# Value products for two units at a time in two context attentions of a gated cross-attention stack

## The chip, the cores and the metric

The kernel runs on one core of a Trainium2 chip. The metric is the device time of one execution in microseconds (us), as the median of several executions; lower is better. The profile is one further execution of the same program, recorded by the hardware profiler. Its engines are PE (TensorE, with its weight loads listed apart as PEld), DVE (VectorE), ACT (ScalarE), POOL (GpSimd) and SP (SyncE).

## The reference

The model is a stack of four gated blocks over `x` of shape 4 x 512 x 128 (4 batches of 512 tokens). Each block adds a cross-attention and a feed-forward stage, both scaled by a gate. Two of the eight stages are attentions of the 512 tokens of a batch over a context of 77 tokens, with 16 heads of 8 numbers each:

```python
# stage L1 (with ctx as memory and as kv), and stage L3 (own keys and values, biases, and a mask)
qh = (q @ w_q).reshape(B, L, 16, 8).transpose(0, 2, 1, 3)
attn_score = einsum('bhid,bjd->bhij', qh, k) / sqrt(8)      # L3: + mask * -9e10
attn_prob  = softmax(attn_score, axis=-1)
out        = einsum('bhij,bjd->bhid', attn_prob, v)         # then @ w_concat, gated, added to x
```

The reference of L1 concatenates the context with itself; as both halves are the same, softmax over one half gives the same result, and the kernel computes over the 77 tokens once.

## The kernel before

All eight stages run one after another in blocks; a stage ends before the next one begins. The two attentions over the context are both built by the function `context_attention` (names beginning with `l1x` and `l3x` in the profile). After the projections, its second block is the one that the change touches.

There the work is cut into **units**. A unit is 128 tokens (queries) and 4 heads: its scores are a 128 x 308 tile, 4 heads by 77 context tokens. With 4 batches, 4 groups of 4 heads and 4 tiles of 128 tokens there are 64 units in an attention. Four units with the same batch and head group make a group of 512 tokens; two groups make a **turn** of 8 units (`U`), and 8 turns make the attention. The first and the last turn are written out, the six between them are a loop.

A unit `u` passes through these steps, each on the engine that is named:

- *Scores* (L1058, PE): one product of the placed queries with the keys, 308 columns, into one of four PSUM banks. Float32 products show as two matmul records each.
- *Shift* (DVE): in `l1x` a row maximum (L1145) and a subtraction (L1154); in `l3x` first an addition of the mask (L1137), then maximum and subtraction.
- *Exponentials* (L1106, ACT), 128 x 308.
- *Turn* (L1066, PE): four transposes of 128 x 77 into one PSUM bank, 77 x 512. Two banks alternate by unit.
- *Copy* (L1112, ACT): that bank into `probsT`, 77 x 512, one of two places.
- *Sums* (L1077, PE): the value products. For each of the 4 heads one matmul with 32 stationary columns (8 values, and ones whose product is the sum of the exponentials) and 128 moving columns. Each of the four goes to its own 32 columns of the array (`tile_position=(0, r * 32)`), so that the four can run beside each other. The results of the 4 units of a group lie beside each other in one PSUM bank, `O(j)`.
- *Out* (L1017, DVE in `l1x`, ACT in `l3x`): after every fourth unit that bank into `outT`, 128 x 512.

GpSimd writes the placed queries (L1038) and placed values (L1040) of each group ahead of its use. After the attention, `divide_heads` (from L1185) divides by the sums, and `project` multiplies by the output weights.

What sets the order is the written order on each engine and semaphores between engines; there is no scheduler. PE's order in a turn is in `body` at L1084: turn of unit `u`, scores of unit `u + 4`, sums of unit `u - 1`. ACT does the exponentials of `u + 1`, then the copy of `u`. The sums wait for the copy, the copy waits for the sums that last read its place in `probsT` (L1111), a turn waits for the copy that last read its PSUM bank.

Of the kernel before, what the change touches and what calls it, by code (L numbers as in the profile page):

```python
# [19 lines left out]
P = 128  # L20
B = 4
SEQ = 512
NT = SEQ // P
CTX = 77
# [857 lines left out]
def context_attention(k, name, wq, wk, wv, wo, gate, shared_values, q_bias=None, k_bias=None, v_bias=None, o_bias=None,  # L882
# [17 lines left out]
    with ExitStack() as ctx:  # L900
        def sb(n, shape, dt=F32):
            return k.sb(f"{name}_{n}", shape, dt, ctx)
# [1 line left out]
        qT, kT, keys = sb("qT", [P, B * SEQ]), sb("kT", [P, B, CTX]), sb("keys", [P, B, H, CTX])  # L904
        values = sb("values", [CTX, N, R, D])
        q_place, v_place = sb("q_place", [P, GT, SEQ]), sb("v_place", [CTX, GT, R, 32])
        shifted, probs, probsT = sb("shifted", [P, 4, R, CTX]), sb("probs", [P, PLACES, R, CTX]), sb("probsT", [CTX, 2, R * P])
        neg_max, outT = sb("neg_max", [P, 4, R]), sb("outT", [P, N, SEQ])
        masked = sb("masked", [P, B * NT, CTX]) if mask is not None else None
        heads_out, heads_outT = k.XN, XNT  # L910
# [101 lines left out]
                step(turn + 1, u - U)  # L1012

        def copy_out(eng, copy, turn, j):
            hold(eng, summed, U + turn * U + (j + 1) * NT)
            out = outT[:, bass.ds(turn * GT + j, 1), :].rearrange("p o n -> p (o n)")
            copy(out, O(j)).then_inc(out_copied, 1)  # L1017

# [8 lines left out]
        with nc.Block(no_gpsimd_drain=True) as block:  # L1027
            @block.gpsimd
            def _(pool):


                pool.sem_inc(scored, U)
                pool.sem_inc(summed, U)
                with pool.Fori(0, TURNS) as turn:
                    for j in range(GT):

                        hold(pool, scored, turn * U + (j + 1) * NT)
                        nc.gpsimd.tensor_copy(q_place[:, j, :], qT[:, bass.ds(turn * GT // G * SEQ, SEQ)]).then_inc(placed, 1)  # L1038
                        hold(pool, summed, turn * U + (j + 1) * NT)
                        nc.gpsimd.tensor_copy(v_place[:, j, :, 0:D],  # L1040
                                              values[:, bass.ds(turn * GT + j, 1)].rearrange("s o r d -> s (o r) d")).then_inc(placed, 1)

            @block.tensor
            def _(pe):

                pe.sem_inc(shift_ready, 4)
                pe.sem_inc(copied, 2)
                pe.sem_inc(out_copied, GT)

                def scores(turn, u):  # L1050
                    j, i = u // NT, u % NT
                    if i == 0:

                        hold(pe, placed, (turn * GT + j) * 2 + 1)

                    hold(pe, shift_ready, turn * U + u + 1)
                    mine = keys[:].rearrange("p b h s -> p (b h s)")[:, bass.ds((turn * GT + j) * (R * CTX), R * CTX)]
                    nc.tensor.matmul(ps[:, u % 4, 0:R * CTX], q_place[:, j, i * P:(i + 1) * P],  # L1058
                                     mine, start=True, stop=True).then_inc(scored, 1)

                def turn_probs(turn, u):
                    hold(pe, expd, 4 + turn * U + u + 1)

                    hold(pe, copied, turn * U + u + 1)
                    for r in range(R):
                        ins = nc.tensor.transpose(PT(u)[:, r * P:(r + 1) * P], probs[:, u % PLACES, r, :], k.ident[:])  # L1066
                    ins.then_inc(turned, 1)

                def sums(turn, u):
                    j, i = u // NT, u % NT  # L1070
                    hold(pe, copied, 2 + turn * U + u + 1)
                    if i == 0:

                        hold(pe, placed, (turn * GT + j) * 2 + 2)
                        hold(pe, out_copied, turn * GT + j + 1)
                    for r in range(R):
                        ins = nc.tensor.matmul(O(j)[r * 32:(r + 1) * 32, i * P:(i + 1) * P], v_place[:, j, r, :],  # L1077
                                               probsT[:, u % 2, r * P:(r + 1) * P], start=True, stop=True, tile_position=(0, r * 32))
                    ins.then_inc(summed, 1)

                for u in range(AHEAD):
                    scores(0, u)

                def body(turn, first, last):  # L1084
                    for u in range(U):
                        turn_probs(turn, u)
                        ahead(scores, turn, u + AHEAD, last)
                        if u >= 1:
                            sums(turn, u - 1)
                        elif not first:  # L1090
                            sums(turn - 1, U - 1)
                    if last:
                        sums(turn, U - 1)

                turns(pe, body)

            @block.scalar
            def _(act):

                act.sem_inc(turned, PLACES)  # L1100

                def exponentials(turn, u):
                    hold(act, shift_ready, 4 + turn * U + u + 1)

                    hold(act, turned, turn * U + u + 1)
                    nc.scalar.activation(probs[:, u % PLACES], shifted[:, u % 4], ACT.Exp).then_inc(expd, 1)  # L1106

                def copy_probs(turn, u):
                    hold(act, turned, PLACES + turn * U + u + 1)

                    hold(act, summed, U - 2 + turn * U + u + 1)  # L1111
                    nc.scalar.copy(probsT[:, u % 2, :], PT(u)).then_inc(copied, 1)  # L1112

                exponentials(0, 0)

                def body(turn, first, last):
                    for u in range(U):
                        ahead(exponentials, turn, u + 1, last)
                        copy_probs(turn, u)
                        if mask is not None:  # L1120
                            copies_out(act, nc.scalar.copy, turn, u, first, last)

                turns(act, body)

            @block.vector
            def _(dve):

                dve.sem_inc(expd, 4)

                def add_mask(turn, u):  # L1130
                    n = turn * U + u
                    hold(dve, scored, U + n + 1)

                    hold(dve, expd, n + 1)

                    tile = masked[:].rearrange("p (b i) s -> p b i s", b=B)[:, bass.ds(turn * GT // G, 1), u % NT, :]
                    nc.vector.tensor_tensor(shifted[:, u % 4], S(u), tile.broadcast_to([P, R, CTX]), ALU.add).then_inc(mask_added, 1)  # L1137

                def row_max(turn, u):
                    n = turn * U + u  # L1140
                    if mask is None:
                        hold(dve, scored, U + n + 1)
                    else:
                        hold(dve, mask_added, n + 1)
                    nc.vector.tensor_reduce(neg_max[:, u % 4], S(u) if mask is None else shifted[:, u % 4], AX.X, ALU.max,  # L1145
                                            negate=True).then_inc(maxed, 1)

                def shift(turn, u):
                    n = turn * U + u
                    hold(dve, maxed, n + 1)  # L1150

                    hold(dve, expd, n + 1)
                    mine, m = shifted[:, u % 4], neg_max[:, u % 4]
                    nc.vector.tensor_tensor(mine, S(u) if mask is None else mine, m.unsqueeze(2).broadcast_to([P, R, CTX]),  # L1154
                                            ALU.add).then_inc(shift_ready, 1)


                def body(turn, first, last):
                    for u in range(U):
                        if mask is None:  # L1160
                            ahead(row_max, turn, u + 3, last)
                            ahead(shift, turn, u + 3, last)
                            copies_out(dve, nc.vector.tensor_copy, turn, u, first, last)
                        else:
                            ahead(row_max, turn, u + 2, last)
                            ahead(add_mask, turn, u + 3, last)
                            ahead(shift, turn, u + 2, last)

                if mask is None:
                    for u in range(3):  # L1170
                        row_max(0, u)
                        shift(0, u)
                else:
                    add_mask(0, 0)
                    for u in range(2):
                        row_max(0, u)
                        add_mask(0, u + 1)
                        shift(0, u)
                turns(dve, body)
# [1644 lines left out]
```

## Time and profile before

| | us |
|---|---|
| three executions | 2053.43 (median), 2053.75, 2048.7 |
| the profiled execution's own time | 2055.26 |
| its span, first to last instruction | 2053.4 |
| block of `l1x` with units, first transposes to last sums | 273.4 to 365.9 |
| the same block of `l3x` | 1532.6 to 1625.3 |

Read as follows: the profiled execution took 1.83 us more than the median of the others. The two blocks take about 92.5 us each, 185 us or 9% of the span together. Over the whole span PE is busy for 1795.3 us (87%), DVE for 1284.3 us (63%), ACT for 1044.3 us (51%). The granted clock of TensorE over the span is 0.934 of the full 2.4 GHz; within the two blocks it is 1.00 but for their first microseconds. The chain of waits of this profile covers the end of the program alone and doesn't reach back into the two attentions, so they are read from the timeline.

### The profile page before, as it was taken

Reading aid. Unit: us, or ns where it says so; the run is one execution under the profiler, and the core shown is the slowest. Engines: PE = TensorE matmul, PEld = TensorE weight load, DVE = VectorE, ACT = ScalarE, POOL = GpSimd, SP = SyncE. Lnnn points to the kernel's source line nnn. Section 1 sums busy time; section 2 is a strip of 40 time slices with the busy share of each in tenths; the row PEclk is TensorE's granted clock in tenths of the full one; section 3 lists DMA queues with packets and bytes.
Section 4 is the critical chain, followed back from the end, with each engine's and each line's share of the span. In section 5 each row is a group of like instructions: output and inputs, shape, how many; then the busy total and the mean of one; then the engine's idle time right before and its main releaser. Section 6 shows DMA issues by size and latency. Waiting matters only on the chain. (4 is left out here: it accounts for less than half of the span.)

```text
span 2053.4 us, 45283 instructions
## 1 busy us (share of the span) xinstructions
PE 1795.3 (87%) x13820; PEld 1322.8 (64%) x13820; DVE 1284.3 (63%) x2903; ACT 1044.3 (51%) x2165; POOL 690.9 (34%) x648
## 2 busy tenths in 40 slices
PE   5679889888999997998999899899969979999654
PEld 3557655687888894886687588678745633333554
DVE  5633477528988886664665566466488777776432
ACT  4133356236666655553755555465437526666322
POOL 2000011026777763451353255235221031120065
PEclk9879989889999998999999999999989969999777
DMA  2300000000000000000000000000030000000022
GB/s 72 141 1 0 0 1 0 1 1 1 1 2 1 1 1 1 2 1 3 1 1 1 2 2 0 3 2 1 2 112 0 1 0 1 1 1 1 1 61 61
DMA packets 18806, 25.07 MB, mean 12 GB/s; under 512 B 2043, under 2 KB 15807, under 8 KB 17855
## 3 DMA queue, kind: packets, MB, share of 16 engines
q1 hardware_dynamic: 17599, 20.66, 2.9%
q0 software_dynamic: 1024, 2.10, 0.4%
q8 instruction: 100, 1.64, 0.3%
q14 instruction: 83, 0.68, 0.1%
HBM read 17.64 MB, written 5.11 MB: 11 GB/s over the span
## 5 line engine op out<-in xcount | busy, mean ns | idle before, releaser
L2060 DVE TENSOR_REDUCE l2x_neg_max<-ps 128x1 f32<-128x589 f32 x256 | 195.6, 765 | 168.5 <-PE ps L1868 166.8
L1436 POOL TENSOR_TENSOR l1f_sums<-l1f_sim 128x2048 f32<-128x2048 f32 x64 | 238.4, 3736 | 104.7 <-DVE l1f_chosen L1585 88.9
L1469 PE MATMUL ps<-l1f_diagonal,l1f_chosen 128*128 128x128 f32 x2048 | 239.6, 277 | 24.5 <-DVE l1f_chosen L1585 15.2
L1469 PEld LDWEIGHTS ps<-l1f_diagonal,l1f_chosen 128*128 128x128 f32 x2048 | 234.5, 193 | 35.5 <-DVE l1f_chosen L1585 18.1
L2009 ACT COPY l2x_probsT<-ps 128x256 f32<-128x256 f32 x256 | 95.8, 374 | 218.8 <-PE ps L1896 217.5
L1896 PE MATMUL ps<-ident,product_keys 128*128 128x128 f32 (+1 forms) x1280 | 200.4, 280 | 6.3 <-DVE l2x_probsT L2066 4.3
L2001 ACT ACTIVATE product_keys<-ps,l2x_neg_max 128x589 f32<-128x589 f32 x256 | 194.3, 759 | 5.8 <-DVE l2x_neg_max L2060 4.1
L1789 POOL TENSOR_TENSOR l2x_q_low<-early_experts,l2x_q_high 64x512 fp32r<-64x512 f32 x128 | 163.3, 1276 | 97.1 <-ACT l2x_q_high L1975 71.4
L2659 DVE TENSOR_REDUCE l3f_neg_max<-ps 128x2 f32<-128x1024 f32 x128 | 153.7, 1223 | 62.8 <-PE ps L2542 59.0
L1585 DVE SCALAR_TENSOR_TENSOR l1f_chosen<-l1f_sums,l1f_top,ps 128x1024 f32<-128x1024 f32 x128 | 157.5, 1271 | 33.5 <-ACT ps L1533 32.7
L1913 PE MATMUL ps<-l2x_probsT,product_keys 128*64 128x128 f32 (+1 forms) x2560 | 168.3, 277 | 6.6 <-ACT l2x_probsT L2009 3.4
L1533 ACT ACTIVATE ps<-l1f_sums,l1f_neg_max 128x1024 f32<-128x1024 f32 x128 | 141.6, 1117 | 48.2 <-DVE l1f_chosen L1585 47.6
L1896 PEld LDWEIGHTS ps<-ident,product_keys 128*128 128x128 f32 (+1 forms) x1280 | 136.0, 144 | 37.9 <-issue 26.6
L2566 PE MATMUL ps<-l3f_q_place,l3f_k_place 32*128 32x512 f32 x512 | 147.0, 639 | 12.8 <-DVE l3f_neg_max L2659 12.7
L1913 PEld LDWEIGHTS ps<-l2x_probsT,product_keys 128*64 128x64 f32 (+1 forms) x2560 | 138.4, 137 | 28.7 <-issue 28.7
L2542 PE MATMUL ps<-l3f_k_place,l3f_q_place 32*128 32x512 f32 x512 | 150.5, 675 | 2.3 <-DVE l3f_neg_max L2659 1.4
L2066 DVE COPY l2x_probsT<-ps 128x384 f32<-128x384 f32 x256 | 139.9, 548 | 8.8 <-PE ps L1896 8.7
L1868 PE MATMUL ps<-l2x_k_stack,l2x_q_high 128*128 (+2 forms) x512 | 135.6, 346 | 6.3 <-ACT product_keys L2001 6.3
L1868 PE MATMUL ps<-l2x_k_stack,l2x_q_low 128*128 (+2 forms) x512 | 130.2, 335 | 0.0
L2566 PEld LDWEIGHTS ps<-l3f_q_place,l3f_k_place 32*128 32x128 f32 x512 | 52.1, 185 | 94.4 <-DVE l3f_neg_max L2659 49.8
L1806 POOL COPY product_keys<-l2x_inverse 128x512 f32<-128x512 f32 x32 | 19.6, 613 | 272.2 <-DVE l2x_inverse L2071 272.2
L1868 PEld LDWEIGHTS ps<-l2x_k_stack,l2x_q_high 128*128 128x128 f32 x512 | 77.2, 190 | 26.0 <-issue 25.8
(439 smaller groups left out, 3435.8 us busy)
## 6 DMA issues: line engine op xcount, KB each, us to landing
early_experts<-in_l0f_w SPq DMA_DIRECT2D x2, 1024.0 KB
early_experts<-in_l3f_w SPq DMA_DIRECT2D x1, 2048.0 KB, 7.6
product_keys<-in_l3f_w SPq DMA_DIRECT2D x1, 2048.0 KB, 12.5
sorted_rows<-zeros SPq DMA_DIRECT2D x1, 1472.0 KB, 16.4
l3m_rows<-sorted_rows SPq DMA_DIRECT2D x4, 320.0 KB, 4.7
product_keys<-in_l1f_wq SPq DMA_DIRECT2D x1, 1024.0 KB, 7.1
product_keys<-in_l1f_wqT SPq DMA_DIRECT2D x1, 1024.0 KB, 9.0
sorted_y<-l3m_y SPq DMA_DIRECT2D x2, 512.0 KB, 3.2
```

Source lines behind the costliest of these rows:

```text
L1436: nc.gpsimd.tensor_tensor(sums[:, n % SUM_SLOTS].rearrange("p h (i j) -> p h i j", i=K), sim[:, t % 2, h:h + 2, :].unsqueeze(3).broadcast_ ...
L1469: ins = nc.tensor.matmul(TURNED[:, c * P:(c + 1) * P], chosen[:, n % CHOSEN_SLOTS, h % 2, c * P:(c + 1) * P], diagonal[:, t % 2, h, :], st ...
L1585: nc.vector.scalar_tensor_tensor(out=chosen[:, q % CHOSEN_SLOTS, h % 2, :], in0=sums[:, q % SUM_SLOTS, h % 2, :], scalar=top[:, t % 2, h, ...
L1789: nc.gpsimd.tensor_tensor(q_low[c:y, hp % 2, j, :], qT[a:z, hp, :], q_high[a:z, hp % 2, j, :].bitcast(F32), ALU.subtract).then_inc(q_place ...
L1868: ins = nc.tensor.matmul(S(u, keys), q[:, pair, j, i * P:(i + 1) * P], k_stack[:, (turn * 2 + pair) * 2 + j, keys], start=(part == 0), sto ...
L1896: ins = nc.tensor.transpose(ps[0:rows, piece_bank(part, u), at:at + P], probs[:, u % 2, c * P:c * P + rows], k.ident[:])
L1913: ins = nc.tensor.matmul(ps[j * D:(j + 1) * D, 6, i * P:(i + 1) * P], v_place[0:n, pair, c, j * D:(j + 1) * D], probsT[0:n, duo % 2, j, c, ...
L2001: nc.scalar.activation(probs[:, u % 2, :], S(u), ACT.Exp, bias=neg_max[:, u % 2:u % 2 + 1], accum_out=total[:, pair, i, j:j + 1]).then_inc ...
L2060: nc.vector.tensor_reduce(neg_max[:, u % 2:u % 2 + 1], S(u), AX.X, ALU.max, negate=True).then_inc(maxed, 1)
L2542: nc.tensor.matmul(ps[:, S_BANK[r], :], q_place[rows_of(r), n % SLOTS, i * P:(i + 1) * P], k_place[rows_of(r), n % SLOTS, :], start=True, ...
L2566: nc.tensor.matmul(ps[:, bank, :], k_place[rows_of(r), n % SLOTS, c * P:(c + 1) * P], q_place[rows_of(r), n % SLOTS, :], start=True, stop= ...
L2659: nc.vector.tensor_reduce(out, ps[:, 2 * half:2 * half + 2, :], AX.X, ALU.max, negate=True).then_inc(*maxed.up())
```

## The change

The sums are taken for two units (a *duo*) at once: one matmul for each head has 256 moving columns in place of 128, and the sums stand in PE's order after every second unit in place of every unit. For this the four heads of two units must lie beside each other for each head, so `probsT` becomes `[CTX, 2, R, 2, P]` (two places, each of four heads by two units by 128 tokens), as large for a place as two units. The copy of a unit writes four pieces of 128 numbers, 256 numbers apart, in place of 512 numbers in a row. The semaphore `summed` counts duos now, so those who wait for it wait for half the numbers. The waits of the copy change with it: the copy of a unit in duo `d` waits for the sums of duo `d - 2`.

```diff
-        ... probsT = ... sb("probsT", [CTX, 2, R * P])
+        ... probsT = ... sb("probsT", [CTX, 2, R, 2, P])
...
         def copy_out(eng, copy, turn, j):
-            hold(eng, summed, U + turn * U + (j + 1) * NT)
+            hold(eng, summed, U // 2 + turn * (U // 2) + (j + 1) * (NT // 2))
...
-                pool.sem_inc(summed, U)
+                pool.sem_inc(summed, U // 2)
...
-                        hold(pool, summed, turn * U + (j + 1) * NT)
+                        hold(pool, summed, turn * (U // 2) + (j + 1) * (NT // 2))
...
-                def sums(turn, u):
-                    j, i = u // NT, u % NT
-                    hold(pe, copied, 2 + turn * U + u + 1)
+                def sums(turn, duo):
+                    j, i = duo // (NT // 2), duo % (NT // 2)
+                    hold(pe, copied, 2 + turn * U + 2 * duo + 2)
...
                     for r in range(R):
-                        ins = nc.tensor.matmul(O(j)[r * 32:(r + 1) * 32, i * P:(i + 1) * P], v_place[:, j, r, :],
-                                               probsT[:, u % 2, r * P:(r + 1) * P], start=True, stop=True, tile_position=(0, r * 32))
+                        ins = nc.tensor.matmul(O(j)[r * 32:(r + 1) * 32, i * 2 * P:(i + 1) * 2 * P], v_place[:, j, r, :],
+                                               probsT[:, duo % 2, r].rearrange("s j n -> s (j n)"), start=True, stop=True,
+                                               tile_position=(0, r * 32))
...
-                        if u >= 1:
-                            sums(turn, u - 1)
-                        elif not first:
-                            sums(turn - 1, U - 1)
+                        if u >= 2 and u % 2 == 0:
+                            sums(turn, u // 2 - 1)
+                        elif u == 0 and not first:
+                            sums(turn - 1, U // 2 - 1)
                     if last:
-                        sums(turn, U - 1)
+                        sums(turn, U // 2 - 1)
...
-                    hold(act, summed, U - 2 + turn * U + u + 1)
-                    nc.scalar.copy(probsT[:, u % 2, :], PT(u)).then_inc(copied, 1)
+                    hold(act, summed, U // 2 - 1 + turn * (U // 2) + u // 2)
+                    nc.scalar.copy(probsT[:, u // 2 % 2, :, u % 2, :], PT(u).rearrange("s (r n) -> s r n", r=R)).then_inc(copied, 1)
```

The order on PE, in the first turn of `l1x`. L1066 are the transposes of a unit, L1058 the scores of the unit four ahead, L1077 the sums. Before, units 1 to 3:

```order
L1066 MATMUL ps<-ident,l1x_probs 77x128 x4
L1058 MATMUL ps<-l1x_keys,l1x_q_place 128x308
L1077 MATMUL ps<-l1x_probsT,l1x_v_place 32x128 x4
L1066 MATMUL ps<-ident,l1x_probs 77x128 x4
L1058 MATMUL ps<-l1x_keys,l1x_q_place 128x308
L1077 MATMUL ps<-l1x_probsT,l1x_v_place 32x128 x4
```

The same place of the changed kernel, units 1 to 3:

```order
L1066 MATMUL ps<-ident,l1x_probs 77x128 x4
L1058 MATMUL ps<-l1x_keys,l1x_q_place 128x308
L1066 MATMUL ps<-ident,l1x_probs 77x128 x4
L1058 MATMUL ps<-l1x_keys,l1x_q_place 128x308
L1077 MATMUL ps<-l1x_probsT,l1x_v_place 32x256 x4
L1066 MATMUL ps<-ident,l1x_probs 77x128 x4
```

What moved: an odd unit's scores are now followed by the next unit's transposes, and the sums, 256 columns wide, stand after the even units' scores. The last turn of `l3x` on PE, its last four units, where no scores are left. Before:

```order
L1066 MATMUL ps<-ident,l3x_probs 77x128 x4
L1077 MATMUL ps<-l3x_probsT,l3x_v_place 32x128 x4
L1066 MATMUL ps<-ident,l3x_probs 77x128 x4
L1077 MATMUL ps<-l3x_probsT,l3x_v_place 32x128 x8
```

And of the changed kernel:

```order
L1066 MATMUL ps<-ident,l3x_probs 77x128 x4
L1077 MATMUL ps<-l3x_probsT,l3x_v_place 32x256 x4
L1066 MATMUL ps<-ident,l3x_probs 77x128 x8
L1077 MATMUL ps<-l3x_probsT,l3x_v_place 32x256 x4
L1066 MATMUL ps<-ident,l3x_probs 77x128 x4
L1077 MATMUL ps<-l3x_probsT,l3x_v_place 32x256 x4
```

What moved: the last sums were two lots of one unit; they are one lot of two units now, after the last transposes. On ACT the order stays, and the copy has another shape (77x4x128 for 77x512).

## Rows read from the trace of the kernel before

**Rows 1.** The page's first part: busy time, share of the span, instructions.

```profile
PE 1795.3 (87%) x13820; PEld 1322.8 (64%) x13820; DVE 1284.3 (63%) x2903; ACT 1044.3 (51%) x2165; POOL 690.9 (34%) x648
```

**Rows 2.** Busy time by stretch; after the engines: granted clock, DMA share, GB/s.

```profile
core 0: us, PE busy (x) PEld busy (x) DVE busy (x) ACT busy (x) POOL busy (x), PEclk, DMA share, GB/s
286.00:298.00 12.00, 12.00 (x121) 6.98 (x120) 8.67 (x19) 7.88 (x17) 1.60 (x4) 1.00 0.01 3
1557.00:1569.00 12.00, 12.00 (x117) 6.89 (x120) 10.59 (x26) 8.88 (x19) 1.60 (x4) 1.00 0.00 0
274.20:275.80 1.60, 1.60 (x13) 1.00 (x11) 1.24 (x3) 1.37 (x3) 0.27 (x1) 1.00 0.00 0
```

**Rows 3.** Timeline of PE, one unit in the middle of l1x; start, duration, count.

```profile
302.22 0.42 PE L1077 MATMUL ps<-l1x_probsT,l1x_v_place 77*32 77x128 f32 x8
302.58 0.66 PE L1066 MATMUL ps<-ident,l1x_probs 128*77 128x128 f32 x4
303.08 0.68 PE L1058 MATMUL ps<-l1x_keys,l1x_q_place 128*128 x2
303.69 0.43 PE L1077 MATMUL ps<-l1x_probsT,l1x_v_place 77*32 77x128 f32 x8
304.05 0.66 PE L1066 MATMUL ps<-ident,l1x_probs 128*77 128x128 f32 x4
```

**Rows 4.** Timeline of PE, units 0 and 1 of l1x.

```profile
274.21 0.68 PE L1058 MATMUL ps<-l1x_keys,l1x_q_place 128*128 128x308 f32 x2
274.73 0.60 PE L1066 MATMUL ps<-ident,l1x_probs 128*77 128x128 f32 x4
275.17 0.69 PE L1058 MATMUL ps<-l1x_keys,l1x_q_place 128*128 128x308 f32 x2
275.79 0.43 PE L1077 MATMUL ps<-l1x_probsT,l1x_v_place 77*32 77x128 f32 x8
```

**Rows 5.** Timeline of PE, column-tiled sums of 512 columns in the last stage.

```profile
1717.32 0.61 PE L2589 MATMUL ps<-perceiver,l3f_v_place 128*32 128x512 f32 x4
1717.75 0.61 PE L2589 MATMUL ps<-perceiver,l3f_v_place 128*32 128x512 f32 x4
```

**Rows 6.** Groups by line on ACT, both attentions; busy, mean ns, idle before.

```profile
L1112 ACT COPY l1x_probsT<-ps 77x512 f32<-77x512 f32 x64 | 37.2, 582 | 32.3 <-PE ps L1066 32.3
L1106 ACT ACTIVATE l1x_probs<-l1x_shifted 128x308 f32<-128x308 f32 x64 | 29.4, 459 | 9.2 <-DVE l1x_shifted L1154 9.2
L1017 ACT COPY l3x_outT<-ps 128x512 f32 x12 | 7.0, 584 | 0.0
```

**Rows 7.** Timeline of ACT and PE, the last four units of l1x.

```profile
362.03 0.58 ACT L1112 COPY l1x_probsT<-ps 77x512 f32<-77x512 f32 x1 [0.53 <-PE ps L1066]
362.51 0.46 ACT L1106 ACTIVATE l1x_probs<-l1x_shifted 128x308 f32<-128x308 f32 x1
362.98 0.58 ACT L1112 COPY l1x_probsT<-ps 77x512 f32<-77x512 f32 x1
364.87 0.58 ACT L1112 COPY l1x_probsT<-ps 77x512 f32<-77x512 f32 x1 [0.36 <-PE ps L1066]
...
361.33 0.66 PE L1066 MATMUL ps<-ident,l1x_probs 128*77 128x128 f32 x4
362.28 0.66 PE L1066 MATMUL ps<-ident,l1x_probs 128*77 128x128 f32 x4
365.50 0.43 PE L1077 MATMUL ps<-l1x_probsT,l1x_v_place 77*32 77x128 f32 x8 [0.31 <-ACT l1x_probsT L1112]
```

**Rows 8.** Timeline of DVE, l3x: mask additions, and the longest subtraction of a turn.

```profile
1533.09 0.46 DVE L1137 TENSOR_TENSOR l3x_shifted<-ps,l3x_masked 128x308 f32<-128x308 f32 x1
1535.46 0.47 DVE L1137 TENSOR_TENSOR l3x_shifted<-ps,l3x_masked 128x308 f32<-128x308 f32 x1
1563.92 0.91 DVE L1154 TENSOR_TENSOR l3x_shifted<-l3x_shifted,l3x_neg_max 128x308 f32<-128x308 f32 x1
```

**Rows 9.** One line each, ACT: in four pieces from PSUM, and in a row.

```profile
L353 ACT ACTIVATE l_contextT<-ps,w_cols x1: 609/609/609, 11.0 to 11.0; 128x308 f32<-128x308 f32 x1
L498 ACT COPY l0x_ckT<-ps x1: 416/416/416, 43.8 to 43.8; 128x308 f32<-128x308 f32 x1
```

**Rows 10.** Waits of GpSimd in l1x: in total, times, longest.

```profile
POOL l1x_v_place L1040 <- PE ps L1077: 70.4, 14, 6.4
```

More of the change, by code:

```diff
@@ L906, in context_attention @@
         q_place, v_place = sb("q_place", [P, GT, SEQ]), sb("v_place", [CTX, GT, R, 32])
-        shifted, probs, probsT = sb("shifted", [P, 4, R, CTX]), sb("probs", [P, PLACES, R, CTX]), sb("probsT", [CTX, 2, R * P])
+        shifted, probs, probsT = sb("shifted", [P, 4, R, CTX]), sb("probs", [P, PLACES, R, CTX]), sb("probsT", [CTX, 2, R, 2, P])
         neg_max, outT = sb("neg_max", [P, 4, R]), sb("outT", [P, N, SEQ])
```

## The prediction

> **What bounds the kernel now.** I read the page's first part, then busy time by stretch, then the timeline of PE unit by unit, and last ACT and DVE in the same places. The first shows PE busy for 87% of the span [rows 1], an average over eight stages. The stretches say more: in both context attentions PE is busy for all of 12.00 us in 12.00 us at a granted clock of 1.00 (2.4 GHz), while DVE has 8.67 and 10.59 us and ACT 7.88 and 8.88 us [rows 2]. Nobody keeps PE waiting, so a unit costs what PE needs for it. One unit runs from 302.58 to 304.05, that is 1.47 us: 0.50 us from the first transpose to the scores, 0.61 us from the scores to the sums, 0.36 us from the sums to the next unit's transposes [rows 3]. A busy PE isn't a streaming PE, so the question is what of the 1.47 us goes with the count of sums and not with their columns.
>
> **What one lot of sums costs.** The trace already has a unit without sums behind it, at the start of `l1x`, where unit 0 is followed by unit 1: from the scores to the transposes 0.52 us (274.21 to 274.73), from the transposes to the scores 0.44 us (to 275.17), together 0.96 us [rows 4], also at a granted clock of 1.00 [rows 2]. So one lot of sums costs 1.47 - 0.96 = 0.51 us. It is made of 0.09 us on the way in (0.61 against 0.52), 0.36 us for itself, and 0.06 us on the way out (transposes to scores 0.50 against 0.44).
>
> How much of it is columns? The sums are 8 records, two for each of the four heads' products, that is two waves of four beside each other. The last stage does the same kind of product, 32 columns of the array each and four beside each other, with 512 moving columns: a wave follows the last after 0.43 us (1717.32 to 1717.75) [rows 5]. For 128 columns that is 0.1075 us a wave and 0.215 us for two. The fixed part of a lot is 0.51 - 0.215 = 0.295 us: 0.09 in, 0.145 inside, 0.06 out.
>
> The Trainium skill (TensorEngine Tiling, Key Properties) says that a change of the tiling mode drains TensorE, and TensorE: Matmul & The Clock Gate (Step-by-step) puts a drain at about 128 cycles; an estimate from these two is 0.053 us for each of two drains, 0.107 us a lot. The trace agrees that a change costs something (0.09 and 0.06 us with the weights' load in them) and shows more than the drains. By the skill's figure alone the saving would be 29 x 0.107 = 3.1 us in each attention; I go by the row, which holds all that a lot costs.
>
> **The change, part by part.**
>
> *Sums on PE.* A duo now costs two units without sums and one lot with twice the columns: 2 x 0.96 + 0.295 + 0.43 = 2.645 us, against 2 x 1.47 = 2.94 us. That is 0.295 us saved for a duo, a pitch of 1.32 us a unit. Before, 59 lots stand between the first transposes of unit 0 and those of unit 60; now 29 wide ones do. 59 x 0.51 = 30.1 us become 29 x (0.295 + 0.43) = 21.0 us: 9.1 us less in each attention. I take the fixed part as fixed. If all of it doubled with the width nothing would be saved, and if the 0.145 us inside doubled and only the ways in and out were saved, it would be half; below that the row leaves no room, since columns must be streamed. Both ends are kept for the range.
>
> *The last units.* In the last four units there are no scores, and the transposes come every 0.95 us (361.33, 362.28), just as ACT's copies do (362.03, 362.98, with an exponential between them) [rows 7]. ACT sets the pace there, and a shorter PE saves nothing. Two delays are added: the wide sums before unit 61 hold its transposes and so its copy up by two more waves' columns, 0.215 us, and the last lot, which waits for the last copy (364.87, sums at 365.50 [rows 7]), is 0.215 us longer with the copy of `outT` and the division behind it. 0.43 us in each attention: 9.1 - 0.43 = 8.7 us.
>
> *The copy on ACT.* It writes the same 77 x 512 numbers in four pieces. ACT's copies take 582 ns and its exponentials 459 ns [rows 6]. No row shows ACT writing in pieces. The nearest: an activation that reads four pieces of 77 from PSUM took 609 ns, a copy of 308 numbers in a row 416 ns [rows 9], though the first also scales and adds; so between nothing and 0.19 us more, and no gain, as the numbers are as many. ACT back to back needs 0.95 us for a unit [rows 7], in `l3x` 0.15 us more (584 ns [rows 6] every fourth unit). Even at the upper end that is 1.14 and 1.29 us, under 1.32. I take nothing: the row of the copy itself, 582 ns, is nearest. The cover is PE's pitch; were it gone, each 0.1 us would cost 6 us in an attention.
>
> *Waits that move.* The pitch becomes uneven: an odd unit's transposes are followed by the next ones after 0.96 us, an even unit's after 0.96 + 0.725 = 1.685 us. Take the odd unit's transposes as zero. Its copy starts 0.70 us after (362.28 to 362.98) and may be used 0.63 us after that (364.87 to 365.50) [rows 7], at 1.33. The duo's sums come at 0.96 + 0.44 + 0.61 = 2.01, so the copy is 0.68 us early, and scores stand between, so nothing is queued behind a wait. The transposes at 0.96 need the copy of the even unit before, which may be used at 1.33 - 1.685 = -0.35. A copy's wait for the sums of the duo before the last is met a whole duo, 2.6 us, earlier. In the short gap of 0.96 us ACT must do a copy and an exponential, 0.95 us, and the copies of `outT` come after even units, in the long gap. GpSimd waits for the sums of a group for up to 6.4 us at a time [rows 10] and has four units until its values are read.
>
> *DVE.* It stays as it is, with a shorter pitch over it. In `l1x` it has 8.67/12 x 1.47 = 1.06 us of work in a unit. In `l3x` the same sum gives 10.59/12 x 1.47 = 1.30 us [rows 2], close under 1.32. But where it isn't held up it does two units from 1533.09 to 1535.46, 1.19 us each, and once in a turn of eight an instruction takes 0.91 us for 0.46 [rows 8], 0.06 us a unit: 1.24 us. It covers, narrowly.
>
> **The sum.** 2 x 8.7 = 17.3 us with the unrounded numbers. The profiled execution took 2055.26 us, so 2038.0 us in its like. The median of the three executions is 1.8 us lower, 2053.43 us, and gives **2036 us**, which I predict.
>
> **The rivals.**
>
> *DVE becomes the bound in `l3x`.* For it: 1.30 us by the stretch. Against: 1.24 us where it runs free. At a pitch of 1.40 us `l3x` would save 59 x 0.07 - 0.43 = 3.7 us in place of 8.7: 12.4 us in all, 2041 us. Chance 0.10.
>
> *The inside of a lot grows with its width.* Only the 0.15 us in and out are saved: 29 x 0.15 - 0.43 = 3.9 us in each, 2045.6 us. For it: the 0.145 us are seen at one width only. Against: the waves of 512 columns follow each other after 0.43 us with no more between them than their columns [rows 5]. Chance 0.06.
>
> *It saves nothing.* The whole fixed part doubles, and the tail adds 0.9 us: 2054 us. Against: unit 0 to unit 1, where nothing of it stands [rows 4]. Chance 0.04.
>
> *Slower: the copy in pieces.* If ACT takes twice as long for it, 1.16 us, ACT needs 0.95 + 0.58 = 1.53 us a unit in `l1x` and 1.68 us in `l3x`, and PE waits for it in every unit: 60 x (0.06 + 0.21) = 16 us more, 2070 us. It decides from a copy of 1.10 us in `l1x` and 0.95 us in `l3x` on, where ACT's pitch passes 1.47 us. For it: no row shows this write, and ACT is the engine right behind each transpose. Against: the 0.19 us of the nearest row. The Trainium skill (TensorEngine Tiling, PSUM Bottleneck) warns that tiles speed up TensorE but not the copies out of PSUM, which may then be the bound; here the copies' pace of 0.95 us in the last units is far from it. Chance 0.04.
>
> **How the numbers follow.** The forecast has the rest, 0.76; its own range is 2032 to 2040 us, by the spread of the three executions (2048.7 to 2053.75) and a fixed part of 0.295 us read to some hundredths. The range reaches on to the first two rivals: 2031 to 2046 us. A measurement of this kernel can tell about 0.3% (6 us) from no change. Forecast and first rival lie beyond it, and most of the second (0.38% below the median): faster 0.90. Within it are the third and the rest of the second, 0.06; slower the fourth, 0.04.
>
> **What would show it right or wrong.** In the changed profile the sums should be records of 256 columns, half as many, in waves about 0.215 us apart; the transposes should come after 0.96 and 1.685 us in turn; from unit 0's to unit 60's they should take 9 us less in each attention, with PE still busy for all of a stretch. A copy far over 582 ns on ACT, PE idle before transposes with ACT's exponentials as the releaser, or DVE without idle time in `l3x` would show the rivals. Any change outside the two blocks would be none that I count.

## The result, and the profile after

The changed kernel takes 2028.61 us (median of four executions, 2028.33 to 2030.97), the kernel before 2051.06 us (2048.11 to 2053.75): a ratio of 0.9893, interval 0.9872 to 0.9914. The forecast was 2036 us with a range of 2031 to 2046. It is faster, as forecast, by more than forecast, and the time lies below the range. The profiled execution took 2030.97 us with a span of 2028.3 us, against 2055.26 and 2053.4 us before.

The page's first part, which answers to [rows 1]:

```profile
PE 1771.4 (87%) x13308; PEld 1314.7 (65%) x13308; DVE 1276.9 (63%) x2903; ACT 1045.0 (52%) x2165; POOL 692.3 (34%) x648
```

PE has 512 records fewer, 256 in each attention: 32 lots of 8 that are gone. DVE and ACT have as many as before. Now the same engine in the middle of `l1x` (start, duration, count), which answers to [rows 3]:

```profile
300.25 0.66 PE L1066 MATMUL ps<-ident,l1x_probs 128*77 128x128 f32 x4
300.75 0.68 PE L1058 MATMUL ps<-l1x_keys,l1x_q_place 128*128 x2
301.28 0.60 PE L1066 MATMUL ps<-ident,l1x_probs 128*77 128x128 f32 x4
301.71 0.68 PE L1058 MATMUL ps<-l1x_keys,l1x_q_place 128*128 x2
302.33 0.64 PE L1077 MATMUL ps<-l1x_probsT,l1x_v_place 77*32 77x256 f32 x8
302.90 0.66 PE L1066 MATMUL ps<-ident,l1x_probs 128*77 128x128 f32 x4
```

A duo runs from 300.25 to 302.90, 2.65 us; 2.645 was forecast. The lot itself takes 0.57 us to the next transposes; 0.145 + 0.43 = 0.575 was forecast. From an odd unit's transposes to the next ones it takes 1.03 us and then 1.62, where 0.96 and 1.685 were forecast: the 0.06 us of the way out falls behind the lot, into the odd unit. The copies on ACT, which answer to [rows 6] (busy, mean ns of one, idle before):

```profile
L1113 ACT COPY l1x_probsT<-ps 77x512 f32<-77x512 f32 x64 | 37.2, 581 | 23.2 <-PE ps L1066 21.7
L1113 ACT COPY l3x_probsT<-ps 77x512 f32<-77x512 f32 x64 | 37.2, 581 | 12.9 <-PE ps L1066 11.1
```

581 ns in four pieces, 582 before in a row: writing in pieces costs nothing, and the slower rival, the copy in pieces, is out. PE is still busy throughout a stretch in the middle of either block, as in [rows 2]. The last three rows below are other places, of which more is said now (stretch, its length, busy times of PE, PEld, DVE, ACT and POOL, granted clock, DMA share, GB/s):

```profile
278.00:290.00 12.00, 12.00 (x95) 7.13 (x94) 9.50 (x21) 8.60 (x19) 1.60 (x4) 1.00 0.01 2
1543.00:1555.00 12.00, 12.00 (x90) 7.53 (x88) 10.60 (x27) 9.66 (x20) 2.83 (x6) 1.00 0.00 0
357.20:367.00 9.80, 8.85 (x64) 8.64 (x64) 6.44 (x32) 0.00 (x0) 0.00 (x0) 0.83 0.00 0
778.20:1460.90 682.70, 651.41 (x5450) 505.80 (x5452) 411.91 (x724) 397.74 (x956) 267.31 (x297) 0.99 0.01 2
937.00:967.00 30.00, 25.04 (x155) 17.05 (x154) 12.08 (x21) 11.16 (x21) 7.04 (x8) 1.00 0.01 3
```

The same three places in the trace of before:

```profile
366.70:376.00 9.30, 7.90 (x71) 7.72 (x72) 6.50 (x32) 0.05 (x1) 0.00 (x0) 1.00 0.01 2
786.20:1477.80 691.60, 658.86 (x5450) 510.62 (x5452) 412.41 (x724) 397.10 (x956) 267.45 (x297) 0.98 0.01 2
945.00:975.00 30.00, 24.64 (x144) 18.21 (x143) 7.83 (x14) 6.05 (x12) 2.30 (x4) 0.83 0.01 3
```

Where the 25.1 us between the two spans come from, by stage in the two traces:

| stage | before | after | difference |
|---|---|---|---|
| start to the first transposes of `l1x` (to their weight load) | 272.9 | 272.5 | -0.3 |
| `l1x`, first transposes to the last `outT` | 93.83 | 84.62 | -9.2 |
| its division (last `outT` to the last product with it) | 7.57 | 9.24 | +1.7 |
| attention of the second stage, not touched | 691.60 | 682.71 | -8.9 |
| `l3x`, first transposes to the last `outT` | 93.78 | 85.60 | -8.2 |
| its division | 7.54 | 9.21 | +1.7 |
| all the rest | | | -1.9 |

The two blocks give 17.4 us where 17.3 were forecast: 0.5 us more in `l1x` and 0.5 us less in `l3x` than the 8.7 us of each, so the sum agrees better than its parts. The term of the sums alone, forecast at 9.1 us from unit 0's transposes to unit 60's, is 9.5 us in `l1x` (87.95 to 78.47) and 8.5 us in `l3x` (88.11 to 79.58). Two things stand beside them that no term of the prediction holds. The division's products are the same 64 in both kernels, but the granted clock over them is 0.83 after and was 1.00 before, and each division takes 1.7 us longer. And the attention of the second stage (`l2x`), whose instructions are the same 5450 on PE, is 8.9 us shorter: one place of it is the last row of each fence, 0.83 before and 1.00 after. So the questions for the experiments were three: is the gain of 17.4 us due to the sums, and in both attentions; does the change cause the slower divisions; and is the shorter second stage an effect of the change or a thing that varies by itself?

### The profile page after: what moved, and what is told of

It reads as the page before. It is cut to its first block and busy times, and to the rows that moved or that the text cites. A ratio compares the mean times of both kernels' runs of the same rounds, so it can differ in the third digit from the quotient of the medians.

```text
span 2028.3 us, 44273 instructions
## 1 busy us (share of the span) xinstructions
PE 1771.4 (87%) x13308; PEld 1314.7 (65%) x13308; DVE 1276.9 (63%) x2903; ACT 1045.0 (52%) x2165; POOL 692.3 (34%) x648
```

## Experiments

### Both kernels again

No edit.

> The kernel before once more, to see what the stage that the change doesn't touch (the attention of stage L2, 691.6 us in the first trace of before and 682.7 us in that of after) takes in another execution. Theory 'clock': its length follows the granted clock, which fell in it for some 20 us in the one trace and 3.4 us in the other by chance; so this trace may show anything from 682 to 692 us, shorter where fewer microseconds are granted at half speed, and the times spread over some 2048 to 2054 us, lower where the mean granted clock is higher. Theory 'place': the stage is slow because of where in the program it begins, which is as before; so again 691 to 692 us, and a time of about 2053 us.

> The changed kernel once more. Theory 'clock': the L2 attention takes anything from 682 to 692 us, by the microseconds at half speed in it. Theory 'place': again 682 to 683 us. Both: the two context attentions take 9.2 and 8.4 us less than before from the first to the last transposes; the division behind them, 1.7 us longer in the first trace of after at half speed, is long again if the longer tail of the units lets the clock fall, and short where the fall came by chance.

Measured: the kernel before 2049.27 us (ten executions, 2046.67 to 2055.02), ratio to its like 1.0003 (0.9987 to 1.0019); the changed kernel 2031.54 us (five, 2028.53 to 2036.69), ratio 0.9911 (0.9882 to 0.9941). Beside them the kernel before ran 26 times, from 2042.28 to 2056.88 us with a median of 2050.04. In the traces the second stage's attention took 686.16 and 686.63 us now, where the first pair had 691.60 and 682.71. So the 8.9 us of the first pair are no steady effect: this stage varies from one execution to the next, with the time that the clock spends at half (27 and 17 us in the traces of before, 10 and 17 in those of after). The blocks came out as in the first pair: 93.55 to 84.97 us in `l1x` (-8.6), 93.48 to 85.85 us in `l3x` (-7.6); and both divisions again take 9.2 us behind duos. Theory 'place', with 691 to 692 us again before and 682 to 683 after, is out.

### One attention alone

A parameter that gives one of the two attentions its single sums and plain copy back:

```diff
-                       mask=None):
+                       mask=None, duos=True):
...
+        LOT = 2 if duos else 1
+        UL, NL = U // LOT, NT // LOT
```

> The change in the attention of stage L1 alone; stage L3 keeps single units. Both theories: the units of l1x take 9.2 us less, those of l3x as before. Theory 'place': the L2 attention begins some 8 us earlier, as in after, and takes 682 to 683 us, so about 16 us less than before in all. Theory 'clock': the L2 attention takes what its clock gives, and the time without it is 7.5 to 9 us less than before.

> The change in the attention of stage L3 alone, which comes after the L2 attention; L1 keeps single units. Theory 'place': the L2 attention takes 691 to 692 us as in before, and the whole time is 6.7 to 8.4 us less than before. Theory 'clock': the L2 attention takes what its clock gives, 682 to 692 us, and the whole time is 6.7 to 8.4 us less than before but for that.

Measured: duos in `l1x` alone 2037.96 us, ratio 0.9943 (0.9926 to 0.996); duos in `l3x` alone 2045.21 us, ratio 0.9976 (0.9959 to 0.9993), against 2050.04. By the means that is -11.8 us (give or take 2.0, two standard errors) and -5.4 us (2.8). The traces divide the saving more evenly: the `l1x` block takes 85.18 us with duos in the one and 93.77 with single units in the other (-8.6), the `l3x` block 85.88 and 93.80 (-7.9). What makes the times differ more is outside: with duos in `l3x` its division took 9.20 us, with duos in `l1x` its division took 7.57, and the second stages took 690.31 and 685.04 us. Both halves work, and a slow division comes behind duos, though not behind all.

Why `l3x` gains less is narrowed down by PE's timeline. The changed kernel, second execution, two duos of a turn, with the rows of DVE and ACT that bear on the first:

```profile
1534.58 0.47 DVE L1155 TENSOR_TENSOR l3x_shifted<-l3x_shifted,l3x_neg_max 128x308 f32<-128x308 f32 x1
1534.96 0.58 ACT L1017 COPY l3x_outT<-ps 128x512 f32 x1
1535.44 0.47 ACT L1107 ACTIVATE l3x_probs<-l3x_shifted 128x308 f32<-128x308 f32 x1
1536.31 0.60 PE L1066 MATMUL ps<-ident,l3x_probs 128*77 128x128 f32 x4
1536.79 0.78 PE L1058 MATMUL ps<-l3x_keys,l3x_q_place 128*128 x2
1537.50 0.64 PE L1077 MATMUL ps<-l3x_probsT,l3x_v_place 77*32 77x256 f32 x8
...
1539.09 0.60 PE L1066 MATMUL ps<-ident,l3x_probs 128*77 128x128 f32 x4
1539.53 0.68 PE L1058 MATMUL ps<-l3x_keys,l3x_q_place 128*128 x2
1539.59 0.48 DVE L1138 TENSOR_TENSOR l3x_shifted<-ps,l3x_masked 128x308 f32<-128x308 f32 x1 [0.36 <-PE ps L1058]
1540.14 0.64 PE L1077 MATMUL ps<-l3x_probsT,l3x_v_place 77*32 77x256 f32 x8
```

The scores of the first take 0.71 us to the sums, those of the second 0.61, which is the pace of all in `l1x`. Of the 29 duos of `l3x` that have scores ahead of their sums, 11 have 0.66 to 0.71 us there. That is 0.7 us of the 1 us by which `l3x` falls behind; the loss is a fifth of the 5 us at which the first rival was priced. PE shows no idle time and no releaser at these places.

The rival has DVE as the cause, and the rows speak against that. The shifted scores of the unit whose transposes stand at 1536.31 were done at 1535.05, and DVE was out of work for 0.36 us in the same turn. The unit's exponentials began only at 1535.44, behind ACT's copy of `outT`, which DVE makes in `l1x`. All eleven slow scores follow the transposes of a unit whose exponentials stand right behind that copy. Those exponentials end 0.40 to 0.41 us before the transposes; in all other units of the six middle turns it is 0.49 us or more. So ACT's copy of `outT`, which the prediction put into the long gap and charged nothing for, is the likelier cause. It is not shown: one more such unit, with 0.41 us in the last turn, has scores of 0.61.

### The second stage held at full clock

In the kernel before and in the changed one, idle products are put on PE where it waits at each of the four batch ends of the second stage's attention; nobody reads their results:

```diff
+                            fill(256)
...
+                            fill(512)
...
+                    def fill(n):
+                        nc.tensor.matmul(ps[:, 0, 0:n], k.ident[:], w["l2x_wk"][:, 0:n], start=True, stop=True)
...
+                    fill(256)
...
+                        fill(512)
```

> The kernel before with four idle products added at the end of each of the four batches of the L2 attention (256, 512, 256 and 512 columns on the identity, into a PSUM bank that nobody reads then), where PE waits in several small gaps and where all traces so far show the granted clock fall in some of the batches. Theory 'clock': with the gaps filled the clock stays up, the L2 attention takes 681 to 684 us in the profile (before: 691.6 and 686.2), the time falls to some 2042 to 2045 us and spreads less than the 2042 to 2057 us of before. Rival: the falls there have another cause; the L2 attention takes 684 to 692 us as before, and the products cost up to 1 us a batch on top.

> The changed kernel with the same idle products in the L2 attention. Theory 'clock': the L2 attention takes 681 to 684 us as in the kernel before with the same products, and the difference between the two times is the change's own: 8.8 and 7.9 us less in the units of the two attentions, less up to 1.7 us in each division behind them, so 13 to 17 us with little spread. Rival 'the L2 attention gains from the change': more than 17 us between the two.

Measured: the kernel before with fills 2044.82 us (twelve executions, 2043.77 to 2046.56), ratio 0.9972 (0.9962 to 0.9981); the changed one with fills 2028.16 us (six), 0.9894 (0.9877 to 0.9911); the kernel before beside them 2050.52 us. In the first trace of before the clock fell at such ends (stretches, columns as above):

```profile
953.40:960.20 6.80, 6.08 (x27) 5.73 (x28) 0.42 (x1) 0.00 (x0) 0.00 (x0) 0.50 0.01 1
967.00:970.40 3.40, 3.40 (x5) 1.42 (x5) 0.72 (x2) 0.00 (x0) 0.00 (x0) 0.51 0.03 7
1305.00:1311.80 6.80, 6.13 (x28) 5.76 (x29) 0.42 (x1) 0.00 (x0) 0.00 (x0) 0.50 0.01 4
```

and the same end with fills:

```profile
945.00:975.00 30.00, 27.46 (x170) 18.21 (x167) 11.40 (x20) 10.63 (x21) 6.14 (x7) 1.00 0.01 4
```

With the waits filled no half clock (0.50, which is 1.2 GHz) is left at the batch ends, the stage takes 683.36 and 681.52 us, and the spread of the kernel before shrinks from a standard deviation of 2.7 us to 1.0. So this stage's clock makes most of the spread of the kernel before. In the changed one the fills alone don't show that: six executions still run from 2025.81 to 2033.21 us; with the single sums of the next experiment added, five run from 2025.00 to 2027.80. With it held in both, the change is worth 16.4 us by the means (give or take 2.3). The blocks of these two traces give 8.3 and 8.0 us (93.41 to 85.16, 93.79 to 85.82), and one of the two divisions takes back 1.6 us (9.11 us against 7.54).

### Single sums in the last four units

The last four units of each attention take their sums one by one again, which takes away the delays that the prediction put at 0.43 us. It was also to show whether that wide last lot brings the clock down in the division.

```diff
-                        if u >= 2 and u % 2 == 0:
+                        if last and u > NT:
+                            sums_of_one(turn, u - 1)
+                        elif u >= 2 and u % 2 == 0:
...
-                        sums(turn, U // 2 - 1)
+                        sums_of_one(turn, U - 1)
```

> The changed kernel with the last four units of each attention as before: their sums are taken for one unit at a time, all others for two. Theory 'tail': the duos of the last four units leave PE with longer idle gaps (0.67 us before the last sums, against 0.31), so the clock falls in the division of heads behind, which took 9.2 us in five of six divisions behind duos and 7.6 us in all six behind single units. Here it takes 7.6 us again in both attentions, and the units end 0.2 to 0.5 us earlier: 3.7 to 4.3 us less than after. Rival 'chance': the divisions take 9.2 us in most traces of this kernel too, and the time is 0.4 to 1 us less.

> Both: single units in the last four and the idle products in the L2 attention. If both theories hold, the gains add: some 2024 to 2028 us, the fastest of all so far and with the smallest spread. If neither does, about 2032 us.

Measured: 2029.48 us, ratio 0.9897 (0.9879 to 0.9915), no different from the changed kernel; together with the second stage's fills 2025.45 us, 0.9876 (0.9859 to 0.9893). The end of `l1x` on PE:

```profile
357.55 0.42 PE L1089 MATMUL ps<-l1x_probsT,l1x_v_place 77*32 77x128 f32 x8
358.29 0.43 PE L1089 MATMUL ps<-l1x_probsT,l1x_v_place 77*32 77x128 f32 x8 [0.32 <-ACT l1x_probsT L1127]
359.88 8.84 PE L1217 MATMUL ps<-ident,l1x_outT 128*128 128x128 f32 x64 [1.16 <-PEq L1027]
```

From the last scores to the end of the last sums it is 5.01 us here and 5.23 us with duos to the end (in `l3x` 5.03 and 5.23): single sums win back 0.2 us an attention. The prediction's term is another difference, that to the kernel before: from unit 60's transposes to the end of the last sums it is 4.60 us before, 4.97 with duos to the end and 4.75 here (in `l3x` 4.62, 4.97 and 4.78). So the tail costs 0.35 to 0.37 us, of 0.43 forecast. The division still takes 8.84 us on PE: in three of the four divisions of these two kernels the clock fell, so it falls without wide last lots too.

### The gap ahead of the division filled

One product of 512 columns on PE behind the last sums, while the last output is copied:

```diff
+                nc.tensor.matmul(ps[:, 0, :], k.ident[:], keys[:].rearrange("p b h s -> p (b h s)")[:, 0:512], start=True, stop=True)
```

> The changed kernel with one 512-column product on TensorE, whose result nobody reads, behind the last value product of each context attention, so that TensorE is busy while the last output sum is copied and scaled. The theory 'gap': the division behind duos takes 9.2 us instead of 7.55 because the granted clock falls to half in the 1.0 to 1.2 us in which TensorE has nothing before it; with the gap filled both divisions take 7.5 to 7.6 us, the product itself delays nothing, and the time is 2 to 3.3 us under that of the changed kernel (2029.8 by the median of nine runs), so 2026 to 2028. The rival: what TensorE does in the whole end of the attention decides the clock, one product of 0.21 us does not matter, both divisions stay at 9.2 us and the time at 2029 to 2031.

> The changed kernel with all three trims together: single sums in the last four units of each attention, idle products at the four batch ends of the second stage's attention, and the idle product in front of both divisions. If the gains add up: 2025.45 of the kernel with the first two, less 2 to 3.3 us for the two divisions, gives 2022 to 2023.5. If the division does not answer to the fill: 2025 to 2026.

Measured: 2034.71 us (six executions, 2028.29 to 2037.77), ratio 0.9926 (0.9909 to 0.9943); with all three trims 2024.59 us (2023.89 to 2026.35), ratio 0.9883 (0.9868 to 0.9898), the fastest version that ran. The end of `l1x` with the fill:

```profile
358.16 0.64 PE L1077 MATMUL ps<-l1x_probsT,l1x_v_place 77*32 77x256 f32 x8 [0.67 <-ACT l1x_probsT L1114]
358.73 1.12 PE L1097 MATMUL ps<-l1x_keys,ident 128*128 128x512 f32 x2
360.37 7.18 PE L1204 MATMUL ps<-ident,l1x_outT 128*128 128x128 f32 x64 [0.51 <-PEq L1027]
```

and its stretch of the division, with the granted clock:

```profile
359.50:369.00 9.50, 7.97 (x69) 7.44 (x69) 6.55 (x33) 0.00 (x0) 0.00 (x0) 1.00 0.00 0
```

The same end in the changed kernel:

```profile
355.77 0.64 PE L1077 MATMUL ps<-l1x_probsT,l1x_v_place 77*32 77x256 f32 x8 [0.67 <-ACT l1x_probsT L1113]
357.57 8.85 PE L1203 MATMUL ps<-ident,l1x_outT 128*128 128x128 f32 x64 [1.16 <-PEq L1027]
```

The clock stays at 1.00, and the 64 products take 7.18 us in place of 8.85, in both attentions of this kernel, the next and the one after (six divisions of six). So the theory of the gap holds for the clock. Its sum doesn't. The expectation had the product at 0.21 us; a float32 product is two records here, and it takes 1.12 us, so the division starts 0.4 us later (from the last scores to the division 6.80 us, 6.39 without). Of 1.67 us a division 1.25 remain. And some goes back behind it: in the trace with all three trims the products of the next stage's folded norm (`ps<-XN`) run from 375.98 to 383.21, 7.23 us, in the one with two trims from 379.35 to 386.01, 6.66 us. In all, from the end of the division of `l1x` to the first scores of the second stage's attention it is 442.4 and 442.5 us in two traces with the fill and 441.3 to 441.7 in four with duos, a slow division and no fill, and from the end of the division of `l3x` to the end of the program 420.3 against 419.2 to 419.6 us. So some 0.9 us goes back, and some 0.3 us is left for a division, too small for the six executions: their time neither shows nor excludes it. At 2034.71 us it lies above the 2026 to 2028 of the expectation; the traced one had 685.99 us in its second stage, the others have no trace. All three trims against two, 2024.59 and 2025.45 us, goes the right way by 0.9 us, within their spread.

Why the clock fell at all is answered in part. Over all traces without this fill it fell in six of eight divisions behind duos, in three of four behind duos with single sums at the end, and in none of eight behind single units; but the gap ahead of them is the same in all three kinds, 1.15 to 1.16 us in `l1x` and 1.01 in `l3x`. So the gap has a part, as the fills show, and the work before it has one; what in that work decides stays open.

### Four units together

As with all three trims, but the lots hold four units, 512 columns:

```diff
-                    if u % 2 == 1:
+                    if u % 4 == 3:
...
-                        elif u >= 2 and u % 2 == 0:
-                            sums(turn, u // 2 - 1)
+                        elif u == 4:
+                            sums(turn, 0)
```

> As the kernel with all three trims, but with one lot of value products for four units (512 columns wide) in place of two, and the last four units still one by one. The prediction's own sum carried on: four units without sums at 0.96 us, 0.295 us fixed and 4 x 0.215 us of columns give 4.995 us, so 1.249 us a unit where two together have 1.322: over 60 units 4.4 us less in the first context attention. In the second one VectorE works 1.19 to 1.24 us a unit and already holds TensorE up about once a turn, so 1 to 3 us less there. Together 3 to 7 us under the kernel with all three trims. Rival one: VectorE or ScalarE sets the pace of both, and the gain is under 1.5 us. Rival two: the fixed part grows with the width (the inside of a lot takes more than the columns), the lot takes over 1.3 us instead of 1.155, and the gain is under 2 us with a lot that is seen to be longer.

Measured: 2030.2 us, ratio 0.9911 (0.9896 to 0.9926), 5.6 us slower than with duos by the medians of four executions each (4.3 by the means, give or take 3.0). The two traced executions took 2025.11 and 2025.19 us, so the loss does not show in these; their blocks do differ. By the traces `l1x` took 82.82 us in place of 84.29 (-1.5, where 4.4 less were forecast) and `l3x` 89.62 in place of 85.24 (+4.4). A lot in `l3x` on PE:

```profile
1540.87 1.06 PE L1077 MATMUL ps<-l3x_probsT,l3x_v_place 77*32 77x512 f32 x8
1541.87 0.66 PE L1066 MATMUL ps<-ident,l3x_probs 128*77 128x128 f32 x4
1542.36 0.68 PE L1058 MATMUL ps<-l3x_keys,l3x_q_place 128*128 x2
```

The lot takes 1.00 us to the next transposes: 0.145 + 4 x 0.215 = 1.005. So neither fixed part nor columns grow with the width, and rival two of this experiment falls. What holds PE up are its neighbours. A stretch of 60 us in the middle of `l3x`:

```profile
1520.00:1580.00 60.00, 56.97 (x337) 32.30 (x335) 50.65 (x126) 46.10 (x97) 8.49 (x21) 1.00 0.00 0
```

and the waits in its last 50 us (who waits for whom: in total, times, longest):

```profile
PE ps L1066 <- ACT l3x_probs L1122: 2.1, 7, 0.4
DVE l3x_shifted L1153 <- PE ps L1058: 7.3, 9, 0.9
```

DVE is busy for 50.65 us and PE for 56.97, so neither is full. In the 1 us of a lot PE makes no scores, and DVE waits for scores for up to 0.9 us; PE's transposes wait for exponentials for 2.1 us in all. A reading that fits both rows is a loop in which each waits in turn, because what lies ready between them is too little for a lot of 1 us; then the first rival holds in kind. The rows don't follow one unit through this loop, so it is argued and not shown. In `l1x` PE shows no such waits, and the 2.9 us that are missing there stand in longer steps between its own groups, which these rows don't explain.

## Why the prediction was right, and where it was wrong

*One lot costs 0.295 us and 0.215 us for each unit's columns.* Right: the inside at three widths with 0.36, 0.57 and 1.00 us, and the whole duo with 2.65 us. The rivals that let the inside grow, or the whole fixed part double, are out. The way out was put behind the wrong unit, which changed no sum.

*9.1 us less in each attention.* From unit 0 to unit 60 two pairs of traces gave 9.5 and 9.0 us in `l1x`, and 8.5 and 8.0 us in `l3x`. The whole blocks, for which 8.7 us each were forecast, gave 9.2 and 8.6 us, and 8.2 and 7.6 us: 16.8 us for both on average. That the first pair came to 17.4 is in part luck. In `l3x` the scores of every third duo take some 0.1 us longer; ACT's copy of `outT` is the likelier cause and DVE, the first rival's, the less likely one, and neither is shown. The Trainium skill (TensorEngine Tiling, Key Properties) has a drain at a change of the tiling mode; by its drains alone 3.1 us an attention were estimated (for 29 lots; 30 go, which makes it 3.2). The runs show 7.6 to 9.2, so the row of the whole lot was the one to go by.

*The tail.* 0.35 to 0.37 us an attention for a forecast of 0.43: the right size.

*The copy.* Right: 581 ns. The slower rival rested on it; the trace shows the copy at its old pace, and ACT waiting 21.7 us for transposes in `l1x`.

*"Any change outside the two blocks would be none that I count."* This step failed, and with it the range. From profile to profile the kernel lost 25.1 us: the 17.4 of the blocks, 8.9 in the second stage, 2.2 in all the rest, less 3.3 us in the divisions. The slow divisions go with duos (nine of twelve without fill, none of eight behind single units), and came unforeseen: the trace of before showed a wait of PE ahead of them, and a clock at 1.00 that the prediction took as given. The second stage varies from one execution to the next: in the second pair it made +0.5 us.

*The base and its spread.* The forecast's own range took the spread of three executions, 2048.7 to 2053.75, as that of the kernel. This part failed too. The 54 further executions of the kernel before, beside the experiments, run from 2042.28 to 2057.00 us, with a mean of 2050.2. So the base of 2053.43 us stood 3 us high, which alone takes the forecast to 2033; and nine executions of the changed kernel run from 2028.33 to 2036.69 with a mean of 2031.0, of which the four of the result lay at the lower end. So the 7.5 us from 2036.1 to 2028.61 are 3.3 us of the base, 1.9 us between the forecast gain of 17.3 us and the 19.1 us by which the two means differ, and 2.4 us by which the four lay under the nine. The first and the last come from which executions happened to be taken. A range for one median of such a kernel needs some 5 us to either side before any term of the sum is doubted, an estimate from single executions that spread with a standard deviation of 3 us in either kernel and medians of three and four of them; the low end of 2031 left that out.

What stays open: the nine against the 54 differ by 19.1 us by their means, the traces of the blocks and divisions account for 16.8 - 3.3 = 13.5 us. With the second stage held the difference is 16.4 us, with 1.6 us of slow divisions in it. The traces without fills in the second stage lean to one side: in the five with duos in `l1x` this stage took 682.4 to 686.6 us (684.6 on the mean, 10 to 18 us of it at half clock), in the three with single units 686.2 to 691.6 us (689.4, 17 to 27 us). The fills lean the same way: they took 5.7 us off the mean of the kernel before and 2.3 us off that of the changed one. Whether the changed kernel really has a better clock there on average, and why duos in `l1x` should bring that, or whether nine executions and eight traces had luck, these runs can't tell.

## What to carry to other kernels

Where PE is full and small products stand in lots between other work, price a lot as fixed plus columns from two widths in the trace, and halve the number of lots; and look at the neighbours before widening further: with lots of 1 us one of the two attentions here lost 4.4 us, while PE and DVE each waited a part of the time. Before forecasting a median within 0.5%, look where the granted clock falls in stages that the change doesn't touch, and take the range from that and not from three executions.

## What the runs showed that I had not expected

A wait of PE of 1.0 to 1.16 us, the same before and after, had the granted clock at 1.00 behind it with single units, and behind duos mostly part of the division at half (0.83 on the mean); one product in the wait kept the clock in six of six. A copy from PSUM that writes four pieces of 128 float32 takes 581 ns, as one piece of 512. And in the second stage's attention, which no edit touched, the time at half clock went from 10 to 27 us from trace to trace, and the stage with it from 682.4 to 691.6 us.
